# Gathered rows summed by TensorE, and one unrolled program with signals between its stages

### What does this kernel compute?

```python
scores, idx = jax.lax.top_k(sim, PK_TOPK)                 # per half, 16 of 64
score = (scores[0][..., :, None] + scores[1][..., None, :]).reshape(b, n, HEADS, 256)
final_scores, pk_idx = jax.lax.top_k(score, FINAL_TOPK)   # 16 of 256
final_scores = jax.nn.softmax(final_scores, axis=-1)
...
# per token and head: sum over 16 rows of final_scores * keys_table[row], and the same of values_table
```

### What does the change do?

The row table is gathered per token: one indirect transfer brings the 8 x 16 = 128 rows of one token to the 128 partitions, 736 transfers per batch. For that the row numbers and weights are transposed after the top-k. VectorE spreads the weights of 64 tokens at a time over the heads (a block-diagonal mask), and TensorE makes, per token, one product with the 128x128 block of rows as the loaded side and the 128x8 weights as the moving side. 32 tokens fill a PSUM bank, which ScalarE copies to a transposed array of keys and values. The products are put between TensorE's own instructions by a count of microseconds given per place (`eat`), at 1.27 us per token; what is left is taken by `flush` ahead of a back. In odd heads the key and the value halves of the table are exchanged. GpSimd issues nothing but the gathers. In Mamba, the sum over states moves from GpSimd to TensorE, in PSUM. The loops are unrolled into a single block; semaphores are never cleared, each stage waits for the last signals of the one before. PSUM banks are moved so that one is free for the sums.

```diff
-    def issue(self, pool, upto, most=1 << 30):
-        while self.active and self.started < upto and most:
-            f, k = divmod(self.started, HALF)
-            s = f % SLOTS
-            if f >= SLOTS and k == 0:
-                pool.wait_ge(self.used, f - SLOTS + 1)
-            n = f // 2 * TOPK + f % 2 * HALF + k
-            pool.indirect_dma_start(self.rows[s][:, k, :], None, self.table,
-                                    bass.IndirectOffsetOnAxis(ap=c.idx[:, n:n + 1], axis=0)).then_inc(self.landed[s], 16)
-            self.started += 1
-            most -= 1
...
-    def eat(self, dve):
-        c, nc, f = self.c, self.c.nc, self.eaten
-        s, (i, h) = f % SLOTS, divmod(f // 2, PH)
-        n = f // 2 * TOPK + f % 2 * HALF
-        r = self.rows[s][:, :, :]
-        dve.wait_ge(self.landed[s], 16 * HALF * (f // SLOTS + 1))
-        self.link(dve, nc.vector.tensor_tensor(r, r, bc(c.wgt[:, n:n + HALF], [P, HALF, 2 * D], 2), ALU.mult))
-        o = c.kv[:, i, :, h * D:(h + 1) * D]
-        rs = r.rearrange("p k (s d) -> p s d k", s=2)
-        part = self.part[:, :].rearrange("p (s d) -> p s d", s=2)
-        nc.vector.tensor_reduce(part if f % 2 else o, rs, AX.X, ALU.add).then_inc(self.used, 1)
-        if f % 2:
-            dve.wait_ge(self.used, f + 1)
-            self.link(dve, nc.vector.tensor_tensor(o, o, part, ALU.add))
-        self.eaten += 1
...
+    def at(self, n):
+        return self.sem, self.base + n
+    def now(self):
+        return self.sem, self.sent
+def after(eng, signals):
+    for sem, value in signals:
+        eng.wait_ge(sem, value)
...
+SLOTS, PER = 8, 4
+SUMS = 32
+TILE = 64
+TILES = -(-TW // TILE)
+SUMS_BANK = 7
+PACE = 1.27
+LAG = 4
...
+    def plan(self, consumed):
+        self.builds[self.phase] = []
+        while self.tiles < TILES * min(self.ready, self.room) and (self.tiles < 3 or self.end(self.tiles - 3) <= consumed):
+            self.builds[self.phase].append(self.tiles)
+            self.tiles += 1
...
+    def build(self, dve):
+        c, nc = self.c, self.c.nc
+        for tile in self.builds.get(self.dve_phase, []):
+            b, t = divmod(tile, TILES)
+            n = min(TILE, TW - t * TILE)
+            if tile >= 3:
+                dve.wait_ge(self.used.sem, self.end(tile - 3) // PER)
+            shape = [P, n, PH]
+            nc.vector.tensor_tensor(self.spread[tile % 3][:, 0:n, :], bc(c.wgtT[:, b % 3, t * TILE:t * TILE + n], shape, 2),
+                                    bc(c.W("headmask"), shape, 1), ALU.mult).then_inc(*self.built.by(1))
+        self.builds[self.dve_phase] = []
+        self.dve_phase += 1
...
+    def eat(self, pe, us, most=1 << 30):
+        if 0 < self.phase < self.steps:
+            self.plan(self.marks[self.phase - 2] if self.phase >= 2 else self.entry)
+        total = self.reach()
+        self.came = min(self.came + us / PACE, self.token + SLOTS * PER, total)
+        upto = int(self.came) - LAG if most > SUMS else self.token + most
+        upto = min(upto, self.end(self.tiles - 1) if self.tiles else 0, (self.token // SUMS + 1) * SUMS)
+        while self.token < upto:
+            n = self.token
+            b, t = divmod(n, TW)
+            group, half = n // PER, n // SUMS
+            if n % PER == 0:
+                pe.wait_ge(self.landed[group % SLOTS], 16 * PER * (group // SLOTS + 1))
+            if n % SUMS == 0 and half:
+                pe.wait_ge(self.copied.sem, half)
+            tile = b * TILES + t // TILE
+            if t % TILE == 0:
+                pe.wait_ge(self.built.sem, tile + 1)
+            at = n % SUMS * PH
+            last = pe.matmul(c.ps[:, SUMS_BANK, at:at + PH], self.rows[:, group % SLOTS * PER + n % PER, :],
+                             self.spread[tile % 3][:, t % TILE, :], start=True, stop=True)
+            if n % PER == PER - 1:
+                last.then_inc(*self.used.by(1))
+            self.token += 1
+        self.came = max(self.came, float(self.token))
+        self.marks.append(self.token)
+        self.phase += 1
...
+            act.wait_ge(self.used.sem, (half + 1) * SUMS // PER)
+            nc.scalar.activation(c.kvT[:, :, t:t + SUMS], c.ps[:, SUMS_BANK, 0:SUMS * PH].rearrange(
+                "p (t h) -> p h t", h=PH), ACT.Copy).then_inc(*self.copied.by(1))
+            self.halves += 1
...
+    def issue(self, pool, b, table):
+        for g in range(TW // PER):
+            group = b * TW // PER + g
+            if group >= SLOTS:
+                pool.wait_ge(self.used.sem, group - SLOTS + 1)
+            for k in range(PER):
+                t = g * PER + k
+                pool.indirect_dma_start(self.rows[:, group % SLOTS * PER + k, :], None, table,
+                                        bass.IndirectOffsetOnAxis(ap=c.idxT[:, b % 3, t:t + 1], axis=0)).then_inc(
+                                            self.landed[group % SLOTS], 16)
...
+            def add_y(g):
+                pe.wait_ge(*outp.at(g + 1))
+                for s in range(2):
+                    last = pe.matmul(c.ps[:, YBANK + s, 0:H], c.W("ident"), hc[g % 2][:, s * H:(s + 1) * H],
+                                     start=False, stop=(g % DS == DS - 1))
+                last.then_inc(*summed.by(1))
...
+                    add_y(g - 1)
+                c.gather.eat(pe, 4.2)
...
+def flush(c):
+    c.gather.enter(steps=100)
+    block, before = c.block, c.before
+    steps = 0
+    @block.tensor
+    def _(pe):
+        nonlocal steps
+        after(pe, before)
+        while c.gather.token < c.gather.reach():
+            c.gather.eat(pe, 1e6, most=SUMS)
+            steps += 1
+    @block.scalar
+    def _(act):
+        after(act, before)
+        for n in range(steps):
+            c.gather.copy(act, n)
+    @block.vector
+    def _(dve):
+        after(dve, before)
+        for n in range(steps):
+            c.gather.build(dve)
+    c.before = before + [c.gather.copied.now()]
...
-    gather = lambda every: c.fetch.start(table, every)
-    front(c, x, 0)
-    swap(c, rows=0)
-    gather(7.8)
-    front(c, x, 1)
-    front(c, x, 2)
-    c.fetch.finish()
-    swap(c, rows=1, load=0)
-    back(c, 0, fetch=lambda: gather(6.8))
-    front(c, x, 3)
-    c.fetch.finish()
-    with nc.Fori(2, B) as b:
-        swap(c, rows=b - 2, load=b - 1)
-        back(c, b - 1, fetch=lambda: gather(5.4))
-        c.fetch.finish()
-    swap(c, load=B - 1)
-    back(c, B - 1)
-    positional(c, dist)
-    with nc.Fori(0, B) as b:
...
+    with nc.Block() as block:
+        c.block = block
+        setup(c, weights, raw)
+        front(c, x, table, 0)
+        front(c, x, table, 1)
+        front(c, x, table, 2)
+        back(c, 0)
+        front(c, x, table, 3)
+        back(c, 1)
+        back(c, 2)
+        back(c, 3)
+        positional(c, dist)
+        for b in range(B):
+            tail(c, out, b)
```

More of the change, by code:

```diff
@@ L99, in __init__ @@
         self.kept = {}
-        self.last = None
+        self.before = []
+        self.input_read = []
         def sb(name, shape, dt=F32):
@@ L125, in __init__, with select @@
         self.at = 0
[L127 to L135, removed]
+        self.kvT = sb("gathered_T", [P, PH, TP])
+        self.idxT = sb("rows_T", [P, 3, TP], I32)
+        self.wgtT = sb("row_weights_T", [P, 3, TP])
+        self.gather = Gather(self)
+        ring = self.gather.rows[:, :, :].rearrange("p k n -> p (k n)")
+        self.repeated = [ring[0:D, s * GH * GK:(s + 1) * GH * GK].rearrange("p (h r) -> p h r", h=GH) for s in range(2)]
+        self.poso = ring[:, 2 * GH * GK:2 * GH * GK + B * NT * D].rearrange("p (b t d) -> p b t d", b=B, t=NT)
+    def select(self, b):
+        self.h = self.hall[:, b, :].rearrange("p (t d) -> p t d", d=D)
     def W(self, name):
@@ L154, in sems @@
         if stage not in self.kept:
-            self.kept[stage] = [self.nc.alloc_semaphore(f"{stage}_{n}") for n in names]
+            self.kept[stage] = [Signal(self.nc.alloc_semaphore(f"{stage}_{n}")) for n in names]
+        for signal in self.kept[stage]:
+            signal.base = signal.sent
         return self.kept[stage]
[L158 to L162, removed]
@@ L184, in __init__ @@
+SLOTS, PER = 8, 4
[5 more added lines that the diff above has]
+LAG = 4
+class Gather:
     def __init__(self, c):
         self.c = c
[L186 to L189, removed]
@@ L247, in finish @@
-    def finish(self):
-        c = self.c
[L250 to L268, removed]
@@ new lines, in __init__, with enter, end @@
+        self.kv_read = []
+        self.token = self.tiles = self.halves = 0
+        self.came = 0.0
+        self.phase = self.dve_phase = 0
+        self.marks, self.builds = [], {}
+    def enter(self, steps=1):
+        assert not any(self.builds.values()), self.builds
+        assert self.halves == self.token // SUMS
+        self.marks, self.builds, self.phase, self.dve_phase = [], {}, 0, 0
+        self.steps, self.entry = steps, self.token
+        self.plan(self.token)
```

(257 more changed lines are left out.)

2021 lines of the change are left out of this document (927 added, 1094 removed).

### What did one profiled run look like?

How to read it: one execution, slowest core, us unless ns; L and a number is a source line. 1 busy time by engine, 2 the same in 40 slices (tenths; PEclk the granted TensorE clock), 3 DMA queues, 4 the chain that set the end, 5 groups by cost and what they waited for, 6 DMA issues and landing times. The chain is left out here.

```text
span 7582.9 us, 56724 instructions
## 1 busy us (share of the span) xinstructions
PE 4052.3 (53%) x16564; PEld 2425.8 (32%) x16564; DVE 4443.7 (59%) x10745; ACT 1726.4 (23%) x3553; POOL 3483.8 (46%) x3236
## 2 busy tenths in 40 slices
PE   4222102200967852108469607469609897878878
PEld 2010001100534520005235304235305455545545
DVE  5878787698555456794455534455532335655554
ACT  2011001100312211002112202112203235644544
POOL 3127776676656456716677566677660000000000
PEclk7555555555755555556655657555657578778768
DMA  1000111011111110101111111111110000000000
GB/s 50 0 14 20 44 48 29 26 47 44 46 40 45 32 34 19 42 14 44 42 48 49 40 45 45 42 49 49 40 44 1 0 1 5 1 2 1 2 2 2
DMA packets 102667, 217.39 MB, mean 29 GB/s; under 512 B 52288, under 2 KB 52288, under 8 KB 102080
## 3 DMA queue, kind: packets, MB, share of 16 engines
q0 software_dynamic: 98304, 201.52, 10.1%
q1 hardware_dynamic: 4032, 11.98, 0.4%
HBM read 212.55 MB, written 0.75 MB: 28 GB/s over the span
## 5 line engine op out<-in xcount | busy, mean ns | idle before, releaser
L212 POOL DMA_INDIRECT fetched<-in_table_dram,rows x3072 | 3156.6, 1028 | 1823.3 <-issue 895.2
L237 DVE TENSOR_TENSOR fetched<-fetched,row_weights 128x1024 f32<-128x1024 f32 x384 | 484.5, 1262 | 668.5 <-DMA fetched<-in_table_dram,rows 550.1
L1021 ACT ACTIVATE arena<-psum,arena 128x256 f32<-128x256 f32 (+6 forms) x768 | 496.8, 647 | 1445.2 <-DVE arena L1064 728.6
L923 PE MATMUL psum<-arena 64*128 64x256 f32 (+4 forms) x1280 | 647.3, 608 | 89.0 <-PEq L1433 85.2
L939 PE MATMUL psum<-weights,arena 128*128 128x128 f32 (+1 forms) x2816 | 563.9, 324 | 188.3 <-ACT arena L992 98.7
L444 PE MATMUL psum<-weights,normed 128*64 128x128 f32 x192 | 47.6, 420 | 1144.9 <-DVE normed L437 1144.9
L952 PE MATMUL psum<-arena 128*32 128x128 f32 (+3 forms) x3712 | 653.3, 325 | 0.0
L1064 DVE TENSOR_REDUCE arena<-psum 128x1 f32<-128x735 f32 (+5 forms) x384 | 294.8, 769 | 459.7 <-PE psum L927 274.0
L952 PEld LDWEIGHTS psum<-arena 128*32 128x32 f32 (+3 forms) x3712 | 461.3, 144 | 133.2 <-issue 95.8
L939 PEld LDWEIGHTS psum<-weights,arena 128*128 128x128 f32 (+1 forms) x2816 | 386.2, 167 | 262.3 <-ACT arena L1021 208.4
L1061 DVE TENSOR_REDUCE arena<-psum 128x1 f32<-128x256 f32 (+2 forms) x384 | 151.7, 395 | 486.8 <-PE psum L927 484.9
(11 more groups left out here) (308 smaller groups left out, 7151.5 us busy)
## 6 DMA issues: line engine op xcount, KB each, us to landing
fetched<-in_table_dram,rows POOLq DMA_INDIRECT x3072, 2.5
weights<-in_weights_dram SPq DMA_DIRECT2D x1, 7169.5 KB, 22.9
arena<-in_x_dram SPq DMA_DIRECT2D x4, 392.0 KB, 3.1
arena<-in_raw_dram SPq DMA_DIRECT2D x1, 1540.0 KB, 6.4
arena<-in_dist_dram SPq DMA_DIRECT2D x1, 687.5 KB, 4.1
out_dram<-hidden SPq DMA_DIRECT2D x4, 160.0 KB
out_dram<-hidden SPq DMA_DIRECT2D x4, 23.8 KB
```

The source lines that it names most:

```text
L212: pool.indirect_dma_start(self.rows[s][:, k, :], None, self.table, bass.IndirectOffsetOnAxis(ap=c.idx[:, n:n + 1], axis=0)).then_inc(self. ...
L237: self.link(dve, nc.vector.tensor_tensor(r, r, bc(c.wgt[:, n:n + HALF], [P, HALF, 2 * D], 2), ALU.mult))
L923: last = pe.matmul(c.ps[:, sbank(u) + a // 512, 0:b - a], q(h, j), k(h, t0 * P + a, t0 * P + b), start=True, stop=True)
L1021: nc.scalar.activation(probs[u % 2][:, 0:w], sc[u % 2][:, 0:w] if pos else S(u, w), ACT.Exp, bias=nb[:, u:u + 1], scale=rowscale(h, j) if ...
```

### How long did it take before?

| | |
|---|---|
| median of 3 executions | 7549.23 us (7533.06 to 7555.99) |
| profiled execution, its own time | 7584.48 us |
| span in its profile | 7582.9 us |
| TensorE products / loads | 4052.3 us (53%) / 2425.8 us (32%) |
| VectorE | 4443.7 us (59%) |
| ScalarE | 1726.4 us (23%) |
| GpSimd | 3483.8 us (46%) |
| granted TensorE clock, mean | 0.602 of full |
| indirect gather | 3072 transfers, 201.52 MB, 10.1% of the DMA engines |

### What was expected?

The gather issued by GpSimd was taken to bound the kernel. Cumulative sum: fronts 1455 us, first back and fourth front 2700, next two backs 4780, last back 5430, positional stage and tails 6630; taken as 6550, range 6300 to 6830.

### Did it help?

New time over old: 1.0248, so slower.

| | before | after |
|---|---|---|
| median of the executions | 7541.15 us (7527.39 to 7555.99, 4) | 7729.63 us (7677.73 to 7776.95, 4) |
| ratio to before | | 1.0248, 95% interval 1.0171 to 1.0325 |
| profiled execution: time, span | 7584.48, 7582.9 us | 7704.28, 7702.5 us |
| TensorE products / loads | 4052.3 / 2425.8 us | 5735.6 / 3875.3 us |
| VectorE | 4443.7 us | 3181.4 us |

What follows compares the result with a forecast made beforehand.

Steps and rivals of the forecast that it cites:

- A load and a short product cost 0.24 to 0.36 us per token, 700 to 1060 us in all: TensorE's added work per gathered token: a 128x128 load and short product, 0.24 to 0.36 us, 700 to 1060 us in all.
- With TensorE's products a back takes 760 us instead of 690: In the backs: about 690 us without a gather, 760 us once TensorE's products are added.
- The other stages stay as they are, less 20 us for barriers: Positional stage and tails, with no gather, keep their 1222 us, less 20 us for barriers.
- The first front: Start of the span: setup and first front together were put at 480 us.
- The last back, put at 650: The fourth batch's back was put at 650 us, ending at 5430 us in the sum.
- The pacing eats some 480 of 736 rows in a back, and a flush of about 280 us follows: Inside a back fixed pacing eats some 480 of 736 tokens; the next two backs take 760 us plus 280 of flush.
- VectorE loses its weighting and reducing: VectorE no longer weights and reduces the gathered rows, 485 + 724 us of its work.
- The one stream runs on and the gather ends earlier: GpSimd issues 2944 transfers held only by slots and signals; floor for the last one 4160 us, 1500 us earlier.
- The slower side: TensorE, in program order, stands before rows met too early: 1180 us on top of 6630, near 7800; chance of slower 0.03.

### Why was the prediction wrong?

The forecast was 6550 us (6300 to 6830) and 7730 us was measured: 2.5% slower (interval 1.7 to 3.3%) where 13% faster was forecast.

**The main cause of the outcome is the float32 product per token on TensorE.** With only this product in bf16 the kernel took 6934 us, 796 less than the 7730 of the changed kernel and 8% below the 7541 before. The trace has two instructions per product, 5888 for 2944, each with a load of a 128x128 float32 block of 333 ns (median) and a product of 361 ns; in bf16 there is one, with a load of 104 ns and a product of 168. A back with 477 products took 942 to 958 us, and without a gather 680 to 748 (mean 713): (950 - 713) / 477 = 0.50 us of stage per product, of which 0.45 is TensorE's own busy time on it (215 us for the 477). With 673 products it took 1072 us: (1072 - 713) / 673 = 0.53 us. In bf16 it was (753 - 713) / 477 = 0.08 us.

The Trainium skill, "TensorE: Matmul & The Clock Gate", section "Weight-path perf modes — Fast Weight Load (FWL) and DoubleRow", says that a load of 128 weights gets a fast path only if the type is not float32. The traces agree in direction, 105 against 333 ns at the same granted clock of 0.50; whether it is this path that makes the difference, no run here shows. Its page "FP8 and Floating Point Precision", section "TensorE Precision Notes", counts four passes for true float32; the trace shows two instructions and nothing inside them.

**Where the forecast failed, step by step.**

- *A load and a short product cost 0.24 to 0.36 us per token, 700 to 1060 us in all.* This step failed. The figures were those of one instruction (92.2 us busy / 384, and the mean of 356 ns) in a row whose count, 384, was that of instructions and not of products: that row comes from 4 backs x 48 products = 192. Per product it gives 92.2 / 192 = 0.48 us. Measured were 1331.5 us of TensorE's busy time for 2944 products, 0.45 us each, and 0.50 to 0.53 us of a back's length.
- *With TensorE's products a back takes 760 us instead of 690.* Failed with it: 951, 958 and 942 us. The forecast also let only 70 us of 477 products show, 0.15 us each, in a stage where TensorE was already busy 660 to 676 us before. TensorE's busy time there was 879 us against 623 in the last back, 256 more, and the stage 951 against 718, 233 longer: nine tenths of it showed.
- *The other stages stay as they are, less 20 us for barriers.* Failed, and was the second cause. Without their gathers the changed kernel took 6164 us and the kernel before 5750: 414 us dearer. The forecast had no term for Mamba's sum over states, which moved from GpSimd to four float32 instructions a step on TensorE. Mamba without a gather went from 160 to 211 us; with the sum in bf16 it took 179, and that edit alone gained 198 us in all (7532). The first front took 525 us with its setup and not 480, and the tails 1122 instead of 1076. The last back, put at 650, took 719.
- *The pacing eats some 480 of 736 rows in a back, and a flush of about 280 us follows.* Right: 477 rows and 300 us.
- *VectorE loses its weighting and reducing.* Right, and it paid where VectorE bounds: top-k under a gather fell from 386 to 244 us, which is 3 us more than it takes without any gather, with 189 products beside it. Fronts 1 and 2 became 245 us shorter together, and back 0 began 200 us sooner.
- *The one stream runs on and the gather ends earlier.* Failed: it ended at 5707 us instead of 5667, since GpSimd waited 1464 us for slots. The larger part of that wait was the shadow of the products: in bf16 it was 609 us with the pacing untouched, and the gather ended at 4944 us.

The slower side had been named as TensorE standing before rows that have not landed, with a time near 7800 us. That the measured 7730 lies near it is chance. TensorE did stand so for 659 us in all, 371 of them in the flushes ahead of backs 0, 2 and 3, but it was not the cause: with the product in bf16 it stood longer, 1048 us, and the kernel was 796 us faster.

**Added up:** the gather cost 1791 us before and 1566 after, 225 less, while the stages besides it became 414 us dearer. The sum is the 189 us between the medians. Against the forecast, 6550 us less 5730 for the stages without a gather (5750 - 20) had left 820 us for the gather. It cost 746 more than that, and the other stages 434 more: together the 1180 us by which the forecast missed. The two times without a gather are of one execution each, so these shares hold to some tens of us.

**The pacing** is a smaller matter. With 0.9 instead of 1.27 us per token the kernel took 7567 us, as fast as before (ratio 0.998 to 1.004). With the bf16 product and that pacing together it took 6943 and 6959 us, against 6934 with the product alone: the backs reached the gather's pace (917 and 926 us with their flush), and the fronts gave it back. One constant doesn't fit both kinds of stage.

**What stays open:** why backs without a gather became about 50 us longer, and the tails 9 to 11 us each. Their work is nearly the same (2408 against 2384 TensorE instructions), and PSUM banks had been moved there. In the backs nearly all of it is in the windowed attention, with the same 864 instructions in 198 us before and in 221 to 279 after. The granted clock was lower with it, 0.51 to 0.72 against 0.77 to 0.78, and over the whole back 0.60 to 0.68 against 0.68 to 0.69. At the same clock of 0.68 a back took 680 us against 663 to 666, so most of the loss comes with the lower clock; whether a tighter rotation of banks came first, and the clock followed, was not tried. Nor were the effect of the unrolling and the signals by themselves, the 19 us of Mamba that bf16 didn't give back, or the two bf16 edits together.

### What carries over to other kernels?

Before work is moved to another engine, price it there in instructions as the trace counts them (a float32 product was a pair of them in every row here), and ask stage by stage which engine bounds: 189 products cost a top-k, which VectorE bounds, 3 us, and 477 cost a back, with its two attentions, their full length. With 2 to 8 moving columns the duration of a product hardly depends on the columns, so what decides is how many instructions it takes and of what type. Leave the moved work out of both kernels once: it separates what the move costs from what the rearrangement around it costs.

### What did the runs show of the hardware?

- A float32 instruction with 128x128 loaded took 361 ns (median) for 8 moving columns; the kernel before had 353 ns for 2. From 2 to 8 columns the number hardly counts.
- The price of such an instruction in a row of its like is not its duration but the step from one start to the next: 213 ns at a granted clock of 0.50 for both of them, since the next load runs beside the product. Two bf16 products in a row took 0.21 us together, two float32 products 1.02 us.
- Four backs with the same 2408 TensorE instructions and no gather took 680, 712, 713 and 748 us within one execution, at granted clocks of 0.68, 0.64, 0.64 and 0.60 (levels 1.2 and 2.4 GHz mixed). TensorE's busy time moved with them, 582 to 656 us, and VectorE's stayed at 236. Most of that is in one stage, the windowed attention, with 221, 241, 241 and 279 us for the same 864 instructions. The spread of whole executions goes the same way: 7677.73 us at a mean clock of 0.598 and 7776.95 at 0.588.
